# Patch-embedding stage of an eight-core kernel: broadcast rows spread by matrix products, fewer weight loads, image placement issued by the next stage, filler products

**Trace summary.** How to read it: one execution, slowest core, us unless ns; L and a number is a source line. 1 busy time by engine, 2 the same in 40 slices (tenths; PEclk the granted TensorE clock), 3 DMA queues, 4 the chain that set the end, 5 groups by cost and what they waited for, 6 DMA issues and landing times. The chain is left out here.

```text
span 458.0 us, 10534 instructions; the slowest of 8 cores (450.3 to 458.0 us)
## 1 busy us (share of the span) xinstructions
PE 368.6 (80%) x4046; PEld 266.4 (58%) x4046; DVE 341.2 (74%) x826; ACT 220.4 (48%) x470; POOL 171.0 (37%) x192
## 2 busy tenths in 40 slices
PE   0298569986888878997889987698999968898896
PEld 0297456766766677676776767354555534453362
DVE  3797553888978889688896878779999896944322
ACT  1302146867678576685766666246544223320230
POOL 3410123452265412445124452342768544723000
PEclk9999677999999899898998999899999998966985
DMA  6988591153702835116051030000000000000001
GB/s 125 227 214 203 153 249 41 29 125 99 125 22 50 210 78 130 17 54 176 1 118 28 3 89 1 2 0 0 1 1 1 1 0 1 1 0 1 0 1 44
DMA packets 18374, 30.05 MB, mean 66 GB/s; under 512 B 3296, under 2 KB 12103, under 8 KB 18324
## 3 DMA queue, kind: packets, MB, share of 16 engines
q1 hardware_dynamic: 18132, 28.99, 26.8%
q0 software_dynamic: 192, 0.39, 0.3%
HBM read 28.76 MB, written 0.50 MB: 64 GB/s over the span
## 5 line engine op out<-in xcount | busy, mean ns | idle before, releaser
L1897 POOL TENSOR_TENSOR y<-y,cstate 128x328 f32<-128x328 f32 x48 | 59.8, 1247 | 54.9 <-DVE cstate L1854 54.6
L915 POOL TENSOR_TENSOR shift<-key_bias,neg_max 128x384 bf16<-128x384 bf16 x64 | 53.0, 859 | 70.5 <-DVE neg_max L745 70.5
L1660 ACT ACTIVATE decay<-dt,a_neg 128x326 f32<-128x326 f32 x48 | 27.0, 565 | 55.8 <-DVE state L1846 55.4
L1415 PE MATMUL bank<-u,wC 128*128 128x328 f16 (+1 forms) x240 | 44.2, 317 | 8.0 <-DVE cstate L1854 5.8
L1415 PE MATMUL bank<-u,wB 128*128 128x328 f16 (+1 forms) x240 | 44.8, 320 | 0.0
L1846 DVE TENSOR_TENSOR_SCAN state<-decay,inp 128x328 f32<-128x328 f32 x48 | 41.3, 859 | 0.3
L1415 PEld LDWEIGHTS bank<-u,wC 128*128 128x128 f16 (+1 forms) x240 | 22.5, 102 | 25.8 <-DVE cstate L1854 13.3
L745 DVE TENSOR_REDUCE neg_max<-txt_scores 128x6 f32<-128x768 f32 x32 | 29.1, 950 | 7.9 <-PE txt_scores L397 7.9
L598 ACT ACTIVATE probsT<-txt_scores 128x768 f32<-128x768 f32 x32 | 25.9, 811 | 16.8 <-PE txt_scores L414 15.7
L1834 DVE TENSOR_TENSOR inp<-bank,dtu 128x328 f32<-128x328 f32 x48 | 23.1, 480 | 12.8 <-PE bank L1415 12.7
L1415 PEld LDWEIGHTS bank<-u,wB 128*128 128x128 f16 (+1 forms) x240 | 23.9, 102 | 13.3 <-issue 2.0
(11 more groups left out here) (289 smaller groups left out, 908.5 us busy)
## 6 DMA issues: line engine op xcount, KB each, us to landing
tok_w<-in_tok_w SPq DMA_DIRECT2D x5, 729.0 KB
w_qkv_raw<-in_wqkv SPq DMA_DIRECT2D x12, 240.0 KB
w_raw<-in_w SPq DMA_DIRECT2D x12, 192.0 KB
w_raw<-in_w SPq DMA_DIRECT2D x4, 576.0 KB
stage<-in_wB SPq DMA_DIRECT2D x12, 192.0 KB
stage<-in_wC SPq DMA_DIRECT2D x12, 192.0 KB
w_qkv_raw<-in_wqkv SPq DMA_DIRECT2D x4, 480.0 KB
w_raw<-in_w SPq DMA_DIRECT2D x4, 384.0 KB
```

The costliest lines, as they stand in the source:

```text
L915: nc.gpsimd.tensor_tensor(shift[:, r], key_bias[:, g % B:g % B + 1, :].to_broadcast([P, 3, S]), neg_max[:, r].unsqueeze(2).to_broadcast([P ...
L1415: last = nc.tensor.matmul(bank[:, 0:W2T], w[0:r, a, n * P:(n + 1) * P], u16[0:r, j, b, :], start=(k == 0), stop=(k == len(PASSES) - 1))
L1660: nc.scalar.activation(decay[:, n % 2, :, 1:], dt[:, j, segment(n)].rearrange("p (s t) -> p s t", s=2)[:, :, 1:], ACT.Exp, scale=a_neg[:, ...
L1897: nc.gpsimd.tensor_tensor(total, total, cstate[:, n % 2, :], ALU.add).then_inc(s_acc, 1)
```

**Timings so far.**

| what | value |
| --- | --- |
| runs of the kernel before | 460.18, 465.87, 473.95 us; median 465.87 us |
| profiled execution | 459.75 us |
| span of its slowest core (core 1) | 458.0 us; all cores 450.3 to 458.0 us |
| mean granted TensorE clock, core 1 | 0.920 |
| busy share, TensorE products | 80% |
| busy share, VectorE | 74% |
| busy share, ScalarE | 48% |
| busy share, GpSimd | 37% |
| bytes moved | 30.05 MB, mean 66 GB/s |

**Task.**

```python
def reference(x, x_txt, mask, ...):
    # image: 96 x 96 x 3, five shifted copies, 16 x 16 patches -> 36 tokens of 3840 values
    xs = _shifted_concat(x)
    normed = _layernorm(_patchify(xs, 16), gamma, beta)
    img = jnp.einsum('bnd,de->bne', normed, W) + b            # e = 192
    # text: 128 tokens, 4 layers, 12 heads
    h = layer_norm(emb_word[input_ids] + emb_pos[:S][None], emb_ln_s, emb_ln_b)
    for l in range(4):
        q, k, v = heads(h @ Wq[l] + bq[l]), heads(h @ Wk[l] + bk[l]), heads(h @ Wv[l] + bv[l])
        a = band_attention(q, k, v, mask)
        h = layer_norm(h + a @ Wo[l] + bo[l], ln1_s[l], ln1_b[l])
        h = layer_norm(h + gelu(h @ W1[l] + b1[l]) @ W2[l] + b2[l], ln2_s[l], ln2_b[l])
    h = jnp.concatenate([img, h], axis=1)
    h = h + _L0_attn_ref(_layernorm(h), ...)                  # selective scan over 164 tokens
    h = h + _L0_ffn_ref(_layernorm(h), ...)                   # soft mixture of slots
    return h
```

**Modification.**

- `mult`, the two embedding layer-norm rows and the mask are loaded once, to one partition; TensorE multiplies them by a column of ones into PSUM. ScalarE copies `mult` back to SBUF, VectorE reads the other rows out of PSUM. The mask's comparison is made on the one row before it is spread. The tiles `tok_x` and these rows are issued ahead of `ident` and `band`.
- The tail rows of the first layer's attention weights (rows 128 to 191) are loaded once and not three times; ScalarE writes both halves of `w[:, 2]` from that copy.
- The first of the five terms of `w_eff` is made by ScalarE.
- The four transfers that place the image are issued by SyncE as the first thing in the text encoder. The clearing of `stage`, whose space they may still read from, waits for them.
- TensorE makes five filler products (128x128 by 128x512, float16) ahead of each of the five table passes and four ahead of the `w_eff` products.

```diff
...
-    N_ATTN = 6
+    N_ATTN, N_FIRST_ATTN = 6, 4
     N_FFN = 7
...
+    def load_first_attn(self, sp):
+        w, raw = self.io["wqkv"][0], self.qkv_raw
+        for dst, src in ((raw[:, 0], w[0:P]), (raw[0:D1, 2], w[P:D]), (raw[D1:D1 + 1, 2], w[D:D + 1]), (raw[96:97, 2], w[D:D + 1])):
+            sp.dma_start(dst, src).then_inc(self.attn_loaded, 16)
...
     def load_attn_rows(self, sp, l):
...
     def attn_high(self, act, l):
-        act.wait_ge(self.attn_loaded, 16 * self.N_ATTN * (l + 1))
+        act.wait_ge(self.attn_loaded, 16 * (self.N_FIRST_ATTN + self.N_ATTN * l))
         w, scalar = self.qkv[:, l % 2], self.nc.scalar
...
     def first_attn_high(self, act):
-        act.wait_ge(self.attn_loaded, 16 * self.N_ATTN)
+        act.wait_ge(self.attn_loaded, 16 * self.N_FIRST_ATTN)
         w, scalar = self.qkv[:, 0], self.nc.scalar
...
         scalar.mul(self.qkv_high3[:], self.qkv_raw[:, 2], self.low_scale[:, 0:1]).then_inc(self.attn_scaled, 1)
-        scalar.mul(w[:, 2], self.qkv_raw[:, 1], W_SCALE).then_inc(self.attn_high_done, 1)
+        scalar.mul(w[0:D1, 2], self.qkv_raw[0:D1, 2], W_SCALE)
+        scalar.mul(w[D1:P, 2], self.qkv_raw[0:D1, 2], W_SCALE).then_inc(self.attn_high_done, 1)
...
-def text_encoder(nc, io, sem, H, consts, weights, ssm_weights, small, key_bias, f_h, image_placed):
+def text_encoder(nc, io, sem, H, consts, weights, ssm_weights, small, key_bias, f_h, image_placed, place_image):
     ident, ident_bf, half, q_scale = (consts[k] for k in ("ident", "ident_bf", "half", "q_scale"))
...
+                place_image(sp)
                 load_attn(1)
...
                 last.then_inc(s_const, 1)
-                nc.gpsimd.memset(ssm_weights.stage[:, :, 2], 0.0).then_inc(s_const, 1)
                 for l in range(L):
...
                     shifts(g, 2)
+                    if l == 0:
+                        pool.wait_ge(image_placed, 16 * B)
+                        nc.gpsimd.memset(ssm_weights.stage[:, :, 2], 0.0).then_inc(s_const, 1)
                     if l:
...
         tok_out = sb("tok_out", [R, N_TILES, D])
-        tb = [ctx.enter_context(nc.psum_tensor(f"tok_bank{i}", [P, 512], F32)) for i in range(6)]
+        mult_row, emb_rows = sb("tok_mult_row", [1, 2, WF // 2]), sb("emb_rows", [1, 2, D])
+        mask_row, key_row = sb("mask_row", [1, B * S], I32), sb("key_row", [1, B * S], BF16)
+        ones_bf, warm = sb("tok_ones_bf", [1, P], BF16), sb("tok_warm", [P, 512], F16)
+        tb = [ctx.enter_context(nc.psum_tensor(f"tok_bank{i}", [P, 512], F32)) for i in range(8)]
...
         pos = sb("pos", [P, D])
-        mask_i = sb("mask_i", [P, B * S], I32)
-        emb_s, emb_b = sb("emb_s", [P, D]), sb("emb_b", [P, D])
         emb_stats, emb_mv = sb("emb_stats", [P, B, 6]), sb("emb_mv", [P, B, 2])
         emb_var, emb_rstd = sb("emb_var", [P, B]), sb("emb_rstd", [P, B])
-        s_loads, s_mask, s_dve = sem("txt_small_loads"), sem("txt_mask_loaded"), sem("txt_dve_steps")
-        s_band, s_kb = sem("band_made"), sem("key_mask_made")
+        s_mask, s_dve = sem("rows_loaded"), sem("txt_dve_steps")
+        s_band, s_key = sem("band_made"), sem("key_row_made")
+        s_spread, s_mult = sem("rows_spread"), sem("tok_mult_copied")
         s_id = sem("identity_loaded")
...
             return ap.unsqueeze(1).to_broadcast([P, B, D])
...
+        def place_image(sp):
+            for t in range(N_TILES):
+                sp.wait_ge(s_out, t + 1)
+                for i in range(B // N_TILES):
+                    sp.dma_start(H_img[:, t * B // N_TILES + i, :], tok_out[i * N_IMG:(i + 1) * N_IMG, t, :]).then_inc(s_back, 16)
...
                 sp.dma_start(ids[:], io["ids"]).then_inc(s_ids, 16)
+                sp.dma_start(xw[:], io["tok_x"]).then_inc(s_x, 16)
+                sp.dma_start(mult_row[:].rearrange("a h w -> a (h w)"), io["tok_mult"].unsqueeze(0)).then_inc(s_mask, 16)
+                sp.dma_start(mask_row[:], io["mask"].unsqueeze(0)).then_inc(s_mask, 16)
+                sp.dma_start(emb_rows[:, 0], io["emb_ln_s"].unsqueeze(0)).then_inc(s_mask, 16)
+                sp.dma_start(emb_rows[:, 1], io["emb_ln_b"].unsqueeze(0)).then_inc(s_mask, 16)
                 sp.dma_start(consts["ident"][:], io["ident"]).then_inc(s_id, 16)
                 sp.dma_start(consts["band_f"][:], io["band"]).then_inc(s_id, 16)
-                sp.dma_start(xw[:], io["tok_x"]).then_inc(s_x, 16)
-                sp.dma_start(mult[:], io["tok_mult"].partition_broadcast(R)).then_inc(s_x, 16)
                 sp.dma_start(g5[:], io["tok_g5"]).then_inc(s_w, 16)
...
                 sp.dma_start(b_row[:], io["tok_b"]).then_inc(s_w, 16)
-                sp.dma_start(pos[:], io["pos"]).then_inc(s_loads, 16)
-                sp.dma_start(emb_s[:], io["emb_ln_s"].partition_broadcast(P)).then_inc(s_loads, 16)
-                sp.dma_start(emb_b[:], io["emb_ln_b"].partition_broadcast(P)).then_inc(s_loads, 16)
-                sp.dma_start(q_scale[:], io["q_scale"]).then_inc(s_mask, 16)
-                sp.dma_start(mask_i[:], io["mask"].partition_broadcast(P)).then_inc(s_mask, 16)
+                sp.dma_start(pos[:], io["pos"]).then_inc(s_w, 16)
+                sp.dma_start(q_scale[:], io["q_scale"]).then_inc(s_w, 16)
                 for shift in range(5):
...
                 sp.wait_ge(s_zero, 1)
-                weights.load_attn(sp, 0)
+                weights.load_first_attn(sp)
                 weights.load_attn_rows(sp, 0)
...
                 small.load_early(sp)
-                for t in range(N_TILES):
-                    sp.wait_ge(s_out, t + 1)
-                    for i in range(B // N_TILES):
-                        sp.dma_start(H_img[:, t * B // N_TILES + i, :], tok_out[i * N_IMG:(i + 1) * N_IMG, t, :]).then_inc(s_back, 16)
...
                 nc.vector.memset(ones[:], 1.0)
+                nc.vector.memset(ones_bf[:], 1.0)
+                nc.vector.memset(warm[:], 1.0)
                 nc.vector.memset(half[:], -0.5)
...
                 nc.vector.tensor_scalar(rows_of[:], ids_f[:, 2, :], 0.0, float(V - 1), ALU.max, ALU.min).then_inc(s_rows, 1)
-                dve.wait_ge(s_x, 32)
+                dve.wait_ge(s_mask, 64)
+                nc.vector.tensor_scalar(key_row[:], mask_row[:], 0.0, MASKED, ALU.is_le, ALU.mult).then_inc(s_key, 1)
+                dve.wait_ge(s_x, 16)
+                dve.wait_ge(s_mult, 1)
                 for k in range(N_TILES):
...
                 dve.wait_ge(s_gath, 16 * B)
-                dve.wait_ge(s_loads, 48)
+                dve.wait_ge(s_w, 80)
                 nc.vector.tensor_tensor(H[:], H[:], over(pos[:]), ALU.add).then_inc(s_dve, 1)
...
-                dve.wait_ge(s_mask, 32)
+                dve.wait_ge(s_spread, 3)
                 dve.wait_ge(s_band, 1)
-                nc.vector.tensor_scalar(key_bias[:].rearrange("p b s -> p (b s)"), mask_i[:], 0.0, MASKED,
-                                        ALU.is_le, ALU.mult).then_inc(s_kb, 1)
-                dve.wait_ge(s_kb, 1)
-                nc.vector.tensor_tensor(key_bias[:], key_bias[:], band[:].unsqueeze(1).to_broadcast([P, B, S]), ALU.min)
+                nc.vector.tensor_tensor(key_bias[:], tb[6][:].rearrange("p (b s) -> p b s", b=B), band[:].unsqueeze(1).to_broadcast([P, B, S]), ALU.min)
                 dve.wait_ge(s_rstd_e, 1)
...
                 dve.wait_ge(s_dve, 4)
-                nc.vector.tensor_tensor(H[:], H[:], over(emb_s[:]), ALU.mult).then_inc(s_dve, 1)
+                nc.vector.tensor_tensor(H[:], H[:], over(tb[7][:, 0:D]), ALU.mult).then_inc(s_dve, 1)
                 dve.wait_ge(s_dve, 5)
-                nc.vector.tensor_tensor(H[:], H[:], over(emb_b[:]), ALU.add).then_inc(f_h, B)
-                dve.wait_ge(s_w, 48)
-                for s in range(5):
+                nc.vector.tensor_tensor(H[:], H[:], over(tb[7][:, D:2 * D]), ALU.add).then_inc(f_h, B)
+                for s in range(1, 5):
                     dve.wait_ge(s_w5[s], 16)
-                    if s:
-                        dve.wait_ge(s_gw, s)
+                    dve.wait_ge(s_gw, s)
                     for c in range(NCH):
-                        if s == 0:
-                            last = nc.vector.tensor_scalar(w_eff[:, c, :], w5[:, 0, c, :], g5[:, 0, c:c + 1], None, ALU.mult)
-                        else:
-                            last = nc.vector.scalar_tensor_tensor(w_eff[:, c, :], w5[:, s, c, :], g5[:, s, c:c + 1], w_eff[:, c, :], ALU.mult, ALU.add)
+                        last = nc.vector.scalar_tensor_tensor(w_eff[:, c, :], w5[:, s, c, :], g5[:, s, c:c + 1], w_eff[:, c, :], ALU.mult, ALU.add)
                         if s == 4:
...
                 load_table(nc, EXP_AND_LN)
+                act.wait_ge(s_spread, 1)
+                for i in range(2):
+                    last = nc.scalar.copy(mult[:, i * WF // 2:(i + 1) * WF // 2], tb[3 + i][0:R, 0:WF // 2])
+                last.then_inc(s_mult, 1)
                 for k in range(N_TILES):
...
```

(28 more changed lines are left out.)

**Predicted.** The first block was taken as bound by the five weight tables' arrival and TensorE behind them; outputs and barrier sum to about 4 us, the clock adds 1 us, so 465.87 us less 5 us gives 461 us, range 453 to 467.

**After the run.** New time over old: 0.9872, so faster.

| | before | after |
| --- | --- | --- |
| median | 461.96 us (10 runs) | 454.63 us (10 runs) |
| lowest to highest | 458.33 to 473.95 us | 452.54 to 456.49 us |
| ratio, 95% interval | | 0.9872 [0.9829, 0.9916] |
| profiled execution, span of its slowest core | 459.75, 458.0 us | 453.29, 451.5 us |

The kernel became 1.3% faster, 5.9 us. The medians in the table differ by more, 7.3 us, because some of the ten runs of the kernel before fell in a slower state and the ratio is taken without them; with it, 454.63 us puts the kernel before at 460.5 us. The first three runs of the kernel before, which the prediction had, lay high (median 465.87 us).

What follows compares the result with a forecast made beforehand.

Steps and rivals of the forecast that it cites:

- The barrier: Before the text encoder: leaving the image placement to the text block takes 3.16 us off, less some 0.3 us.
- The clock: Encoder's start, clock 0.50 after TensorE's idle: gap shrinks to some 2 us, part comes back, 1 us on average.
- the first term: First block: fewer loads ahead of the weight tables, less filler time, bring the outputs about 1 us earlier.
- The detour of `mult`: First block, strongest way to the other side: with fillers it delays the block, ending at about 471 us; slower 0.04.
- The fillers: First block's five table passes: five fillers, 0.2 us each, make a pass about 4.2 us, giving back about 0.6 us each.
- VectorE: First block, w_eff: ScalarE's first term relieves a VectorE that isn't last; no size given.
- the loads' gain: First block: about 720 KB less ahead of the tables, some 3.5 us at 195 GB/s.
- later blocks carry the gain on: After the encoder's start: the later blocks don't change and carry the gain of about 5 us to the end.

**Why the prediction was right in size and direction, and where its steps missed.**

**The main cause** of the 5.9 us is the image placement's move behind the barrier, together with the clearing of `stage` that had to follow it. With these two put back into the changed kernel it took 460.90 us, a ratio to the kernel before of 1.0000 [0.9966, 1.0035]; with them alone moved in the kernel before, it took 455.19 us, 0.9865 [0.9793, 0.9938], against 0.9872 for the whole change. All the rest, 1.2 MB fewer loads included, nets zero within these intervals. The gain has three parts.

- **The barrier.** The prediction took the 3.16 us of SyncE's issue off the barrier, less 0.3. From the first image output to the encoder's first transpose the mean over the cores went from 4.28 to 1.02 us: 3.26 us. This held.
- **The clock.** The prediction named the idle of TensorE before the encoder (4.17 us in the trace of before) as the source of the 0.50 clock behind it, and allowed 1 us for getting part back. The idle is 0.84 us now; the clock holds 1.00 through the encoder's start on five of the eight cores, the slowest among them, and falls briefly on three. The stretch from the encoder's first transpose to its first maximum fell from 11.95 to 9.59 us, 2.36 us, of which 1.1 us belong to the next point. That leaves about 1.3 us for the clock by subtraction (an estimate from these rows), more than the 1 us allowed. The source was tested by itself: with placement and clearing back, 16 filler products in the gap brought the same stretch from 12.73 to 10.71 us, 2.0 us, though only some 1.1 us of the kernel's time, with intervals that overlap. The page "TensorE: Matmul & The Clock Gate" of the Trainium skill, section "Part 1: The HAM clock gate", says that the throttled state is the default and that activity releases it; the trace agrees in so far as the 15 projections took 1.78 us on all eight cores behind the long idle, and 1.02 us on five of eight without it.
- **The clearing.** The prediction didn't see this one. GpSimd's clearing of 128x1536 elements (1.38 us) used to run beside VectorE's `no_key` of 128x4 elements, which took 1.55 us; without it 0.24 us. TensorE's first projections wait for what VectorE does next, and started 2.80 us after the first transpose before, 1.70 after. With the clearing alone left late and the placement back before the barrier, `no_key` took 0.24 us, the stretch 10.6 us against 12.9 with both back (cores 0 to 3), and the kernel 459.19 us, 0.9967 [0.9944, 0.9990]. The loads of the state-space weights, which wait for the clearing, moved with it, so what of this is theirs stays open. The page "GPSIMD Engine Reference" of the Trainium skill, section 1 "Specifications", says that GpSimd's interfaces to SBUF are shared with VectorE and names kinds of VectorE instruction that contend there; the trace agrees as far as that the VectorE operation beside the clearing is 1.3 us longer. Whether this operation is of such a kind was not tested.

**The step that failed** is the first term: outputs about 1 us earlier. They came at 47.71 against 46.88 us (mean over the cores), 0.83 us later. The kernel before with placement and clearing alone moved, whose first block is the same as before, had them at 47.86 us in its one profiled execution, so the firm part is that they came no earlier. The prediction took the tables 3.5 us earlier as TensorE's start and charged five fillers 0.6 us on each of five passes. Its own figures leave 0.5 us and not 1, and the four fillers ahead of the `w_eff` products, 0.8 us at its 0.2 us each, were charged nowhere. The traces show three costs that it left out:

- **The detour of `mult`.** TensorE's spreading of `mult` waited for all four rows and took 3.51 us, ScalarE's copy came behind it, and VectorE could use `mult` at 12.29 us and not 9.80. The transposes moved with it, and the first five fillers (2.29 us) stood behind them, so the first pass over the tables began 0.96 us earlier (20.21 against 21.17 us) and not 3.5. Without any fillers it began at 17.99 us, 3.18 us earlier, right behind the transposes: the tables had come about as early as forecast.
- **The fillers.** Each group of five takes 1.24 us at full clock and stood in all five passes; TensorE waited for no table any more, but for one on one core (0.52 us).
- **VectorE.** The prediction called it not last. Its sum of `w_eff` began at 29.47 us and not 27.78, behind the later work with `mult` and on the text's embeddings, and ended only 0.58 us earlier (41.99 against 42.57), although ScalarE had taken the first of the five terms. Without fillers it ended at 42.18 us and TensorE waited for it on every core, 1.55 us on average. On three cores the clock fell as they waited. So with the fillers gone the outputs came at 46.10 us, only 0.78 us before those of the kernel before, though the first pass had begun more than 3 us earlier.

**Where the loads' gain went** follows. With the fillers left out the outputs came 1.61 us earlier than in the changed kernel; with the rows loaded to all partitions and the fillers kept they came 1.68 us later, at 49.39 us, and the kernel took 458.22 us (0.9964 [0.9929, 1.0000]). Spreading and fillers thus about cancel at the outputs. The 4.2 us by which the kernel with repeated rows is slower are more than its outputs explain; 0.7 us lie in the encoder's start, where the clock fell on seven cores and not on three, and the rest was not explained. The time without fillers, 453.39 us (0.9821 [0.9738, 0.9904]), can't be told from that of the changed kernel. The three cores whose clock fell to 0.50 inside its first block took 7.75 us for the 36 `w_eff` products and not 6.07; whether the fillers should be left out stays open.

**That later blocks carry the gain on** held: 4.80 us at the first maximum, 4.81 us at the third block. The end of the span has 5.58 us; the last 0.8 us arise in the third block, which nothing here touches. No run was made to explain them.

**The number.** The prediction subtracted 5 us from 465.87 us, the median of the three runs it had; by the ratio the kernel before stands at 460.5 us. Its 461 us was thus too high by 5.4 us of base and by 0.9 us of gain. That 5 us came so near 5.9 is partly luck: the first term was 1.8 us too high, and the barrier (0.4 us), the clock with the unseen clearing (1.4 us) and the unexplained 0.8 us at the end were too low by 2.6 us together.

**What to carry to other kernels.**

Issues of transfers count as work when a barrier stands behind them: 3.2 us of SyncE's issue delayed the start of the next block for every engine, and the idle that it made TensorE spend cost 1.3 to 2.0 us more at half clock afterwards (1.3 us is what the clearing leaves of the 2.36 us in the encoder's start, 2.0 us came back when filler products filled the idle). Look at the first microseconds behind a barrier for a large memset on GpSimd beside small VectorE operations on the path; move it, or make it earlier. Fillers that stand ahead of a wait are free only while the wait is longer than they are: once the loads were cheaper, 1.24 us of them in each pass held the passes up. But they also cover waits: without them the clock fell inside the block on three of eight cores. And before loads are made cheaper, look at who is next: here VectorE's sum ended at 42.18 us even without fillers, against 42.57 before, and the outputs came 0.78 us earlier where the first pass had begun more than 3 us earlier.

**What was not expected of the hardware.**

A VectorE operation on 128x4 elements took 1.55 us beside a GpSimd memset of 1.38 us, and 0.24 us without it; all eight cores of each of the three profiled kernels that had the two side by side show it. And with 3.4 us of filler products up to the barrier the granted clock still fell on four of eight cores, during about 2 us of little work, while the other four held 1.00 on the same program.
